# Two more stored key/value units, a smaller dynamic-DMA scratch, and twenty pieces of wide work inside the narrow attention

**Profiler page.** The page is one execution under the profiler, slowest core; times in us unless marked ns, Lnnn a source line. Parts: engine busy times, 40 slices in busy tenths (PEclk is TensorE's granted clock), DMA queues, the critical chain, the costliest instruction groups (busy, mean ns, idle before and its releaser), DMA issues.

```text
span 429.0 us, 8257 instructions; the slowest of 8 cores (424.9 to 429.0 us)
## 1 busy us (share of the span) xinstructions
PE 404.4 (94%) x3170; PEld 351.8 (82%) x3170; DVE 252.3 (59%) x501; ACT 245.2 (57%) x458; POOL 130.0 (30%) x136
## 2 busy tenths in 40 slices
PE   6888999998999999899999999999899999999897
PEld 5776888787898766678988878898778888878897
DVE  6668678584757546656444553547364536566743
ACT  2767734835676455537554555355556454667662
POOL 3445232732140302326251451343035410111300
PEclk9689999999999999999999999999999999999999
DMA  6947050230124200503032053125110103011001
GB/s 173 281 125 197 2 147 1 42 108 2 50 63 141 93 2 0 196 2 112 15 122 75 2 174 121 56 97 156 64 51 0 50 2 95 34 70 51 0 2 50
DMA packets 9990, 32.41 MB, mean 76 GB/s; under 512 B 1312, under 2 KB 3168, under 8 KB 9952
## 3 DMA queue, kind: packets, MB, share of 16 engines
q1 hardware_dynamic: 9952, 31.88, 23.7%
HBM read 30.31 MB, written 0.52 MB: 72 GB/s over the span
## 4 chain that ended last, share of the span: by engine, by line
PE 61%; issue 17%; DVE 9%; POOL 5%; DMA 4%; ACT 2%; SPq 1%; POOLq 0%; DVEq 0%; ACTq 0%
PE bank L479 29%; PE bank L724 5%; PE bank L884 5%; PE bank L866 4%; PE bank L625 3%; PE bank L595 3%; DMA early_store<-in_ctxT 3%; PE bank L844 2%; POOL probs_wide L1758 2%; DVE x_norm L1329 2%; PE bank L779 2%; DMA chain_raw<-in_chain 1%; PE bank L463 1%; PE bank L856 1%; PE bank L605 1%
## 5 line engine op out<-in xcount | busy, mean ns | idle before, releaser
L1758 POOL TENSOR_TENSOR probs_wide<-exp_wide,inv_sum 128x256 f32<-128x256 f32 x32 | 21.5, 672 | 122.6 <-DVE inv_sum L1573 122.6
L1286 DVE TENSOR_TENSOR chain_lo<-chain_raw,chain_hi 128x1024 fp32r<-128x1024 f32 x28 | 44.2, 1588 | 12.3 <-ACT chain_hi L982 12.3
L1186 ACT ACTIVATE q_wide<-bank,columns 128x512 f32<-128x512 f32 x32 | 22.0, 686 | 37.6 <-PE bank L479 37.4
L479 PE MATMUL bank<-xT_hi,chain_hi 128*128 128x256 f32 (+1 forms) x148 | 39.0, 346 | 3.2 <-DVE chain_lo L1286 2.3
L479 PE MATMUL bank<-xT_lo,chain_hi 128*128 128x256 f32 (+1 forms) x148 | 37.2, 334 | 0.3 <-DVE xT_lo L1343 0.2
L479 PE MATMUL bank<-xT_hi,chain_lo 128*128 128x256 f32 (+1 forms) x148 | 36.8, 330 | 0.0
L982 ACT ACTIVATE chain_hi<-chain_raw 128x1024 fp32r<-128x1024 f32 x28 | 29.2, 1051 | 12.2 <-DMA chain_raw<-in_chain 8.5
L1561 DVE TENSOR_REDUCE row_max<-bank 128x4 f32<-128x260 f32 x32 | 13.6, 424 | 37.9 <-PE bank L844 37.9
L1715 POOL TENSOR_TENSOR kv_lo<-kv_raw,kv_hi 128x1024 fp32r<-128x1024 f32 x11 | 26.3, 2391 | 22.4 <-ACT kv_hi L988 22.2
L1694 POOL TENSOR_TENSOR rstd<-rstd,minus_half 128x2 f32<-128x2 f32 x14 | 10.2, 729 | 72.2 <-DVE rstd L1322 72.2
L479 PE MATMUL bank<-kv_hi,cT_hi 128*128 128x256 f32 x128 | 28.4, 304 | 3.0 <-DVE late_store L1300 0.9
(11 more groups left out here) (199 smaller groups left out, 1120.7 us busy)
## 6 DMA issues: line engine op xcount, KB each, us to landing
chain_raw<-in_chain SPq DMA_DIRECT2D x28, 512.0 KB, 3.9
kv_raw<-in_kv SPq DMA_DIRECT2D x11, 768.0 KB, 4.5
contexts<-in_kv SPq DMA_DIRECT2D x5, 768.0 KB, 5.0
v_there<-v_here SPq DMA_DIRECT2D x8, 128.0 KB, 3.6
rows<-in_rows SPq DMA_DIRECT2D x1, 640.0 KB, 10.1
contexts<-in_ctx SPq DMA_DIRECT2D x2, 256.0 KB, 3.4
x_norm<-in_xT SPq DMA_DIRECT2D x1, 512.0 KB, 8.1
early_store<-in_ctxT SPq DMA_DIRECT2D x1, 512.0 KB, 13.8
```

The lines of the kernel that those rows point to most:

```text
L479: mm = pe.matmul(to, stationary(left, k), moving(right, k), start=(n == 0 and k == 0), stop=(n == len(parts) - 1 and k == depth - 1))
L1186: nc.scalar.activation(q_wide[:, h % 2, :], front[0][:, :], ACT.Identity, bias=col(f"bq_w{i}", h)).then_inc(front_read[0], 1)
L1286: nc.vector.tensor_tensor(chain_lo[:, at, :], chain_raw[:, b % CHAIN_RAW, :], chain_hi[:, at, :].bitcast(F32), ALU.subtract).then_inc(chai ...
L1758: nc.gpsimd.tensor_tensor(probs_wide[:, h % 2, :, :], exp_wide[:, h % 2, :, 0:SEQ], inv, ALU.mult).then_inc(w_normed, 1)
```

**Old kernel.**

| | before |
|---|---|
| time, median of 3 | 431.14 us |
| profiled execution, span of the slowest core | 429.0 us |
| TensorE matmul busy | 404.4 us (94%) |
| VectorE busy | 252.3 us (59%) |
| ScalarE busy | 245.2 us (57%) |
| GpSimd busy | 130.0 us (30%) |
| narrow attention, about 24.4 to 110 us: TensorE busy | 79.57 of 85.60 us |
| wide attention 1, about 306 to 396 us: TensorE busy | 87.77 of 90.00 us |

**Reference program.**

```python
# L0: narrow cross-attention, 16 heads of 16; L1: narrow cross-attention + MLP (256 -> 1024 -> 256)
# L2: attention over channels; L3: two wide cross-attentions, 16 heads of 128, then an MLP
def _cross_attention(q_in, kv_in, wq, bq, wk, bk, wv, bv, wo, bo, bias_k, bias_v):
    qh = (q_in @ wq + bq).reshape(b, q_len, H, K)          # H = 16, K = 128
    kh = (kv_in @ wk + bk).reshape(b, t, H, K)             # kv_in is the context
    vh = (kv_in @ wv + bv).reshape(b, t, H, K)
    kh = jnp.concatenate([kh, bias_k], axis=1)             # one learned key and value
    vh = jnp.concatenate([vh, bias_v], axis=1)
    logits = jnp.einsum('bqhk,bthk->bhqt', qh, kh) / jnp.sqrt(K)
    ctx = jnp.einsum('bhqt,bthk->bqhk', jax.nn.softmax(logits, axis=-1), vh)
    return ctx.reshape(b, q_len, H * K) @ wo + bo
```

**Patch.** The scratch that the program sets aside for dynamic DMA becomes 512 bytes. The SBUF that this leaves holds two more stores: eight, of which five (not three) lie where the narrow attention's own tiles do not. The tables move: eight more pieces (3, 4, 5, 7, a second one in 9, 15, 17, and a second one in 21) are made in the narrow attention, and eight fewer in wide attention 1 (heads 4, 4, 5, 5, 6, 6, 8, 8). In between the places are the same, with later piece numbers. Unit 0's weights are split ahead of the narrow attention, and its place `"start"` comes before those of the chain's blocks 0 and 1, so that the load of unit 1 is issued ahead of the loads of chain blocks 2 and 3.

```diff
-STORE_UNITS = 6
-EARLY_UNITS = 3
+STORE_UNITS = 8
+EARLY_UNITS = 5
...
-place_pieces(0, "narrow", [6, 8, 9, 10, 11, 12, 13, 16, 18, 19, 20, 21])
-place_pieces(12, "mlp0", [9])
-place_pieces(13, "channel", [1, 1, 2, 3, 5, 6, 7])
-place_pieces(20, "wide0", ["turn", "turn", "late", "first", 4, 4, 5, 5, 6, 6, 7, 7, 8, 8, 9, 9, 10, 10, 11, 11, 12, 12, 13,
+place_pieces(0, "narrow", [3, 4, 5, 6, 7, 8, 9, 9, 10, 11, 12, 13, 15, 16, 17, 18, 19, 20, 21, 21])
+place_pieces(20, "mlp0", [9])
+place_pieces(21, "channel", [1, 1, 2, 3, 5, 6, 7])
+place_pieces(28, "wide0", ["turn", "turn", "late", "first", 4, 4, 5, 5, 6, 6, 7, 7, 8, 8, 9, 9, 10, 10, 11, 11, 12, 12, 13,
                            13, 14, 14, 15, 15, 18])
-place_pieces(49, "wide1", ["turn", "turn", "late", "first", "first", 0, 2, 4, 4, 5, 5, 6, 6, 8, 8])
-place_splits("kv", 0, "narrow", [1, 8, 13])
-place_splits("kv", 3, "mlp0", [3, 9])
-place_splits("kv", 5, "channel", [8])
-place_splits("kv", 6, "wide0", [2, 5, 6, 9, 10, 13, 14, 17])
-place_splits("kv", 14, "wide1", [2, 4])
+place_pieces(57, "wide1", ["turn", "turn", "late", "first", "first", 0, 2])
+place_splits("kv", 0, None, ["start"])
+place_splits("kv", 1, "narrow", [2, 6, 9, 15])
+place_splits("kv", 5, "mlp0", [3, 9])
+place_splits("kv", 7, "channel", [8])
+place_splits("kv", 8, "wide0", [2, 5, 6, 9, 10, 13, 14, 17])
 place_splits("chain", 0, None, ["start", "start"])
...
             nc.scalar.activation(col("gate"), col("gate"), ACT.Tanh).then_inc(gate_ready, 1)
+            kv_high_part(0)
             narrow()
...
             pool.wait_ge(columns_loaded, 16)
+            kv_low_part(0)
+            shift_and_learned_key(0)
             narrow()
...
-    nc = bacc.Bacc("TRN2", target_bir_lowering=False, num_devices=CORES)
+    nc = bacc.Bacc("TRN2", target_bir_lowering=False, num_devices=CORES, dynamic_dma_scratch_size=512)
```

**Forecast.** TensorE's stream was taken to bound the kernel before and after. From 431.1 us, 11.2 came off and 7, 1 and 1.5 were added, giving 429.4; another 0.6 off made 428.8 us, range 425.0 to 432.3.

**After the run.** Change in run time: +2.7%.

The changed kernel takes 443.08 us (median of 4 runs, 442.37 to 443.23) against 431.04 us before: ratio 1.0272, 95% interval 1.0252 to 1.0291. It is slower by 12.0 us.

What follows compares the result with a forecast made beforehand.

Steps and rivals of the forecast that it cites:

- where it took pieces away: Wide attention 1: eight pieces of 1.4 us leave TensorE's path, 11.2 us less.
- the pieces of slots 4, 5, 7, 15 and 17: Narrow attention, TensorE busy there: each piece costs about its full 1.4 us, together 7 us.
- the price of the new start: Front of the narrow attention: later loads and exchange make it come 1.5 us later, partly hidden by slot 3's piece.
- the price of the pieces in slots 3, 9 and 21: Narrow attention: these pieces lie beside waits for VectorE and should cost 1 us of their 4.2.
- this path: Start: exchange of the values behind three loads, then VectorE takes `chain_lo` and `v_block` in turn; 1.5 us later.
- idle time hidden in TensorE's busy share: Idle time that TensorE's busy share hides should give back another 0.6 us.
- The scratch of 512 bytes: Whole kernel: the smaller scratch alone should do nothing, as the trace has no queue of GpSimd descriptors.
- The way to the other side: Narrow attention: late loads and a delayed softmax chain add over 12 us, kernel 432.5 us; slower given 0.26.
- Its other half: Narrow attention: extra pieces also delay the softmax chain between VectorE, GpSimd and ScalarE; no size of its own.

**Why the prediction was wrong.**

Forecast was a gain, 428.8 us with a range of 425.0 to 432.3; measured were 443.1 us. The sum was right where it took pieces away and where it put the pieces of slots 4, 5, 7, 15 and 17 in. Two of its terms failed: the price of the new start, put at 1.5 us, was 7 to 8 us, and the price of the pieces in slots 3, 9 and 21, put at 1 us together, was 6 to 7 us.

**The main cause: late loads at the start, 7 to 8 us of the 12.** The load of key/value unit 1 is put ahead of those of chain blocks 2 and 3 in SyncE's queue, and waits there until GpSimd has finished unit 0, at 26 us. Behind these three comes the exchange of the values (`v_there<-v_here`). TensorE's first attention product needs VectorE's copy of the exchanged values, and VectorE stood idle for 7.13 us until they had landed. It copied until 37.45 us, TensorE began at 37.67, and had idled 5.82 us in one piece; on all eight cores the product starts 0.21 or 0.22 us after that copy. The new start alone, without one piece moved, made the kernel before 7 us slower (438.6 us). With unit 1's load behind the exchange again, and the splits of units 1 to 4 later, the changed kernel took 435.95 us, ratio 1.0089 for 1.0272: 1.83% of 431, 7.9 us, less.

The prediction had this path right: the exchange behind all three loads, and `v_block` and `chain_lo` on VectorE behind it. The step that failed is its size. It reckoned the delay from VectorE, 9.09 of 10 us busy from 30 to 40 us, which takes the two one after the other. After the change VectorE was busy for 3.06 of those 10 us: what costs the time is how late the exchange lands. On the slowest core of each kernel the first exchange landed 2.3 us after its issue before, and at least 7.5 us after it behind the three loads.

ScalarE was late as well. In slot 2 it waited 1.96 us and 0.79 us for the loads of unit 1 and of chain block 2, and `chain_hi` was ready at 35.0 us. With `chain_lo` behind it (1.23 us) the key product that follows the first attention could have started at about 36.2 us, an estimate from these rows, where it did at 39.49. So the exchange is what held TensorE last, and the splits would have kept some of the delay without it. No run changed one of the two alone.

The Trainium skill, on the page "DMA: Bandwidth & Descriptors", section "Queues, rings and completion order", says that each DMA engine takes the descriptors of such a queue in ring order. The traces agree: the four exchanges of the values issued from 20 to 45 us, 128 KB each, land after a median of 4.0 us in the kernel before, where two of them have one large load ahead of them, and of 8.0 us behind the three large loads.

**The clock made the stall dearer.** During the 5.8 us without work the granted clock of TensorE fell to 0.50, 1.2 GHz, and TensorE then worked at it for some 7 us (0.56, 0.50 and 0.66 in the three windows of 4 us from 34 to 46 us). A scoring group of four matmuls took 1.91 us where it takes 1.1 us at the full clock. The products from 37.67 to 44.76 us, 7.1 us, take 4.0 us by rows of such products at the full clock (from start to start 1.05 us for an attention, 1.53 for the keys, 0.80 for scores, 0.64 for the first third of a piece), so an estimate of the clock's share is 3 us of the 7 to 8. The Trainium skill's page "TensorE: Matmul & The Clock Gate", section "What's actually happening", has the array's clock halved when TensorE has been idle; the rows agree. No run separated clock and waiting.

**The second cause: the pieces taken to lie beside waits, above all the two second ones.** With the start of the kernel before put back under the twenty new places, the stretch with slot 9 (softmax exponential 7 to 8) grew by 2.46 us, that with slot 21 (15 to the first MLP) by 3.23 us, and that with slot 3 (0 to 3) by 0.5 us in the medians and 1.5 us on cores at the full clock, where 1 us was put down for all three pieces. All these pieces go to one PSUM bank. The second piece of slot 9 is followed at once by the piece of slot 10, and the two of slot 21 by each other, and the later one waits until VectorE has read the earlier: 0.88 us and 1.01 us of TensorE's time, besides the 1.4 to 1.6 us of the piece. With the second pieces of slots 9 and 21 moved to a free slot and to the first MLP as well, the kernel took 431.3 us, ratio 0.9995, where with them in place it had 1.0092. Of these 4.2 us the stretches show 2.9 us and the median core's span 3.2 us; the rest is that the slowest core stood out by 3.0 us instead of 4.0, and why it did stays open. The piece in slot 3 wasn't hidden either: its 0.5 us in the medians is small because most cores before have a stretch at the lower clock there.

**What was right.** The eight pieces leave wide attention 1 for their full price: 11.2 us were forecast, and 12.0 us came back on every core (74.9 to 62.9 us). The five pieces in slots 4, 5, 7, 15 and 17 cost what was forecast, 7 us: with the start of before put back the stretch with the first three grew by 4.5 us and that with the other two by 2.65 us. That idle time hidden in TensorE's busy share would give back 0.6 us more was not borne out. The scratch of 512 bytes and the eight stores are free: alone they gave a ratio of 0.9997. The Trainium skill, on the page "SBUF — State Buffer", section "SBUF size: 192, 224, or 256?", names this scratch as the place of the descriptors of DMAs that software on GpSimd prepares; the trace agrees, since it has no queue of that kind.

**The way to the other side** that the prediction named was late loads that hold up the slots from 30 to 40 us by 4 us or more, and it was the right one, with too small a price (432.5 us). Its other half, extra pieces that delay the softmax chain, isn't what the runs show: the pieces' extra price is a wait for their own bank. And even without both faults the change doesn't pay: in the kernel with neither, all twenty pieces ahead of wide attention 1, the eight pieces cost 11.5 us (narrow attention 92.9 for 82.9 us and the stretch from there to wide attention 0 78.8 for 77.3, on cores at the full clock) and bring 12.0, and the kernel takes what it took before.

**What to carry to other kernels.**

- Moving work from one stage where TensorE is the bound to another gains only what falls into idle time there. Sum it piece by piece: here single pieces cost 1.3 to 1.5 us and gave back 1.5.
- When a load moves in a queue, list all that stands behind it, the small transfers between buffers too, and find the first product that needs each. Here exchanges of 128 KB behind 1.8 MB of loads held TensorE last, and how busy the copying engine was said nothing of it.
- Where an instruction waits for several things, the profile can name one that ended earlier or isn't needed. Read the waits in the program and compare the ends: here the named read ended 0.6 us before TensorE began, the copy 0.2 us.
- Two products in a row into one bank cost the read between them; spread them. Whether another bank for every second piece would do the same wasn't run.

**What the runs showed of the hardware that was not expected.**

- One idle time of 5.8 us was followed by work at half the clock until some 7 us after TensorE began to work again at 37.7 us (clock 0.50 from 38 to 42 us, 0.66 from 42 to 46, 1.00 after that). The same was seen with the new start alone: clock 0.77 and 0.72 in the windows from 30 to 50 us.
- A shorter wait can do the same later on. In wide attention 0 of the changed kernel's slowest core TensorE was busy 3.27 of 6 us from 274 to 280 us, having waited 2.7 us for a value read, and the next 6 us had a clock of 0.72:

```profile
274.00:280.00 6.00, 3.27 (x39) 3.01 (x36) 2.65 (x5) 2.26 (x4) 3.70 (x3) 1.00 0.45 162
280.00:286.00 6.00, 6.00 (x32) 5.48 (x34) 1.89 (x4) 1.13 (x3) 0.61 (x1) 0.72 0.43 165
```

  On that core wide attention 0 took 101.6 us; most cores, of both kernels, take 98.3 to 98.6, and wait 0.9 to 1.0 us at that place. Some core of the kernel before has it too (101.2 us, after a wait of 2.1 us), so that it belongs to neither kernel, but where the clock falls it adds, with the longer wait, 2.6 to 3.3 us to the core it meets, and the metric is the slowest core.
